# Moving three steps of a normalization by one slot, and writing a prefix sum as two wide products and a scan

**Trace summary.** One profiled execution on the slowest core, in us unless ns is written; L12 is line 12 of the kernel. 1 busy time (PEld: TensorE's weight loads), 2 busy tenths in 40 slices (PEclk: granted clock), 3 DMA queues, 4 the chain that ended last, 5 costly groups with the idle time before them and its releaser, 6 DMA issues.

```text
span 3133.1 us, 52665 instructions
## 1 busy us (share of the span) xinstructions
PE 2930.2 (94%) x14052; PEld 2183.5 (70%) x14052; DVE 1933.5 (62%) x7302; ACT 1640.6 (52%) x3235; POOL 872.6 (28%) x768
## 2 busy tenths in 40 slices
PE   7999799999999999999999999999999996999997
PEld 5888567677777676777776767777676664677775
DVE  3221577777777777777777777777777752233332
ACT  2210355556555555565555555655655553555554
POOL 0000111111122111111221111112211124787887
PEclk9999899999999999999999999999999998999998
DMA  5331400000000000000000000000000007899997
GB/s 168 138 107 65 159 20 17 24 16 16 16 18 21 16 19 22 16 16 16 19 20 16 22 19 16 16 16 20 19 16 25 13 14 194 208 217 217 212 217 151
DMA packets 145336, 200.23 MB, mean 64 GB/s; under 512 B 45808, under 2 KB 120944, under 8 KB 145136
## 3 DMA queue, kind: packets, MB, share of 16 engines
q1 hardware_dynamic: 80960, 164.06, 17.0%
q0 software_dynamic: 62592, 34.19, 7.8%
q10 hardware_dynamic: 1584, 0.15, 0.0%
HBM read 140.27 MB, written 59.94 MB: 64 GB/s over the span
## 4 chain that ended last, share of the span: by engine, by line
PE 69%; DVE 6%; ACT 5%; issue 4%; DMA 3%; DVEq 1%; SPq 1%; POOL 1%; ACTq 0%; POOLq 0%
PE bank L811 12%; PE bank L775 11%; PE bank L745 7%; PE bank L797 6%; PE bank L786 5%; PE bank L720 5%; PE bank L1377 5%; PE bank L740 5%; DMA wx<-wext 3%; DVE z_rest L995 2%; PE bank L694 2%; PE bank L691 2%; PE bank L681 2%; PE bank L683 1%; PE bank L682 1%
## 5 line engine op out<-in xcount | busy, mean ns | idle before, releaser
L866 ACT ACTIVATE a<-bank,ntau 111x221 f32<-111x221 f32 (+1 forms) x1024 | 397.3, 442 | 302.5 <-DVE ntau L1008 301.6
L811 PE MATMUL bank<-at_full,v_full 111*128 111x222 f32 (+1 forms) x2048 | 503.7, 369 | 11.5 <-ACT at_full L882 11.5
L882 ACT ACTIVATE at_full<-bank 111x442 f32<-111x442 f32 x512 | 275.6, 538 | 453.9 <-PE bank L797 453.7
L775 PE MATMUL bank<-k_full,q_only 128*111 128x222 f32 (+1 forms) x2048 | 489.6, 362 | 10.9 <-ACT a L866 10.9
L811 PEld LDWEIGHTS bank<-at_full,v_full 111*128 111x128 f32 (+1 forms) x2048 | 375.0, 196 | 162.0 <-issue 91.8
L992 DVE MAX8 cand<-bank 111x8 f32<-111x221 f32 (+1 forms) x1024 | 352.5, 386 | 209.3 <-PE bank L775 175.3
L1487 POOL DMA_INDIRECT out_T<-yrow,ids x264 | 407.1, 1542 | 131.5 <-issue 79.6
L775 PEld LDWEIGHTS bank<-k_full,q_only 128*111 128x111 f32 (+1 forms) x2048 | 360.4, 180 | 65.2 <-ACT a L866 30.3
L995 DVE MATCH_REPLACE8 z_rest<-cand,bank 111x221 f32<-111x221 f32 (+1 forms) x1024 | 380.3, 380 | 0.3 <-issue 0.3
L999 DVE MAX8 cand<-z_rest 111x8 f32<-111x221 f32 (+1 forms) x1024 | 354.7, 384 | 38.6 <-issue 0.9
L1090 POOL DMA_INDIRECT bins<-xrow,slot_i x256 | 349.0, 1363 | 87.1 <-issue 74.9
(11 more groups left out here) (175 smaller groups left out, 4239.4 us busy)
## 6 DMA issues: line engine op xcount, KB each, us to landing
wb<-wblk SPq DMA_DIRECT2D x88, 768.0 KB
raw<-in_xT SPq DMA_DIRECT2D x32, 792.0 KB, 5.5
xr<-bins SPq DMA_DIRECT2D x88, 216.0 KB, 2.8
h_scratch<-stage SPq DMA_DIRECT2D x8, 888.0 KB, 4.9
h_next<-h_scratch SPq DMA_DIRECT2D x32, 222.0 KB, 6.1
h_res<-h_scratch SPq DMA_DIRECT2D x32, 222.0 KB, 2.5
out_T<-brow SPq DMA_DIRECT2D x32, 222.0 KB
wblk<-wpack SPq DMA_DIRECT2D x9, 512.0 KB, 2.9
```

The lines of the kernel that those rows point to most:

```text
L775: last = nc.tensor.matmul(z[Z_BANK[u]][0:NI[c], c * TP:(c + 1) * TP], q_only[j][p][:, q0:q0 + NI[c]], k_full[p][:, b * TP:(b + 1) * TP], s ...
L811: last = nc.tensor.matmul(y[:, b * TP:(b + 1) * TP], v_full[0:n, b, jc, cols], at_full[u % 2][0:n, jc, :], start=u == 0 and jc == 0, stop= ...
L866: last = nc.scalar.activation(a[u % 2][0:NI[c], c, 0:T], z[Z_BANK[u]][0:NI[c], c * TP:c * TP + T], ACT.Relu, bias=ntau[0:NI[c], u, c:c + 1])
```

**Starting point.**

- time, median of 3 runs: 3138.05 us (3135.6 to 3144.44)
- the profiled execution's own time; its span: 3134.94 us; 3133.1 us
- PE / DVE / ACT / POOL busy over the span: 94% / 62% / 52% / 28%
- share of the chain that ended last: PE 69%, DVE 6%, ACT 5%
- window 440 to 2460 us: PE busy, granted clock: 1938.66 of 2020.00 us, 0.98
- POOL's reciprocal root `rs` of the second norm (L1072): 32 times, 1039 ns each
- DVE's multiplication of the second norm (L951), 500 to 2200 us: 24 times, 616 ns each

**Reference program.**

```python
# x: 64 sequences x 512 steps x 128 features
h = concat([patches(x, p) @ W_p.T + b_p + pos_p + scale_p for p in (8, 16, 32)])   # 221 tokens x 128
q, k, v = heads(layernorm(h) @ W_qkv)            # 8 heads of 64
h = h + (sparsemax(q @ k.T / 8) @ v) @ W_out + b_out
t = layernorm(h)                                 # the "second norm"
shared = sum(gelu(t @ sw1.T + sb1) @ sw2.T) + sb2.sum(0)     # 2 shared experts
probs = softmax(t @ gate_w.T + gate_b)           # 8 experts; the two likeliest of each token are used
routed = sum over the two: prob_e * (gelu(t @ rw1_e.T + rb1_e) @ rw2_e.T + rb2_e)
return h + shared + routed
```

**Change tried.** The second norm's variance product and its DVE step go from slot 5 to the end of slot 6; its scaling (spread2) from slot 7 to the end of slot 8; q of head pair 2 from slot 10 to 9; first shared expert block and gate logits from slot 9 to 10; Exp, softmax, ids and top-2 one slot later each. In the matrix `chosen` the order of columns becomes (choice, expert, chunk) with a fifth, zero column after the four chunks. A DVE scan with a 0/1 mask writes `earlier`, the running sums over the chunks, and the prefix product reads it shifted by one column. So eleven products become two of 80 columns, in slot 16, not 15.

```diff
@@ -117,17 +117,18 @@
 SLACK = 6
 
 
-SHARED = {2: [("q", 1, "h")], 3: [("mean2", 0, "f"), ("k", 1, "h")], 5: [("var2", 0, "f")],
-          6: [("v", (0, 0, 1), "h")], 7: [("spread2", 0, "f")], 8: [("v", (0, 1, 1), "h")],
-          9: [("up", 0, "f"), ("logits", 0, "f")], 10: [("q", 2, "h")], 11: [("xrow", 0, "f")],
+SHARED = {2: [("q", 1, "h")], 3: [("mean2", 0, "f"), ("k", 1, "h")],
+          6: [("v", (0, 0, 1), "h"), ("var2", 0, "f")], 8: [("v", (0, 1, 1), "h"), ("spread2", 0, "f")], 9: [("q", 2, "h")],
+          10: [("up", 0, "f"), ("logits", 0, "f")], 11: [("xrow", 0, "f")],
           12: [("k", 2, "h"), ("up", 1, "f")], 13: [("mean", 0, "n")], 14: [("up", 2, "f")],
-          15: [("prefix", 0, "f"), ("v", (1, 0, 1), "h")], 16: [("q", 3, "h"), ("up", 3, "f")],
-          17: [("var", 0, "n"), ("v", (1, 1, 1), "h")], 18: [("k", 3, "h"), ("up", 4, "f")], 19: [("spread", 0, "n")],
+          15: [("v", (1, 0, 1), "h")], 16: [("prefix", 0, "f"), ("q", 3, "h"), ("up", 3, "f")],
+          17: [("v", (1, 1, 1), "h"), ("var", 0, "n")], 18: [("k", 3, "h"), ("up", 4, "f")], 19: [("spread", 0, "n")],
           22: [("v", (0, 0, 0), "n"), ("up", 5, "f")], 24: [("v", (0, 1, 0), "n"), ("up", 6, "f")],
           26: [("q", 0, "n"), ("up", 7, "f")], 28: [("k", 0, "n")], 29: [("v", (1, 0, 0), "n")],
           31: [("v", (1, 1, 0), "n")], 33: [("base", 0, "f")]}
 UP_AT = {s: arg for s, v in SHARED.items() for what, arg, _ in v if what == "up"}
-EXP_AT, SOFTMAX_AT, TOP2_AT, IDS_AT = 10, 11, 13, 12
+EXP_AT, SOFTMAX_AT, TOP2_AT, IDS_AT = 11, 12, 14, 13
+CH = 5
 COMBINE_AT = 31
 
 
@@ -204,6 +205,7 @@
         rinv = sbuf("rinv", [IC, 32])
         seg = sbuf("seg", [IC, 32])
         mhalf = sbuf("mhalf", [IC, 4])
+        within = sbuf("within", [IC, NBIN * CH])
         worst = sbuf("worst", [IC, UNITS, 2])
         flag = sbuf("flag", [1, 1], I32)
 
@@ -289,6 +291,7 @@
                     nc.gpsimd.memset(mean_w[:], 1.0 / P)
                     nc.gpsimd.memset(seg[:], 1.0)
                     nc.gpsimd.memset(mhalf[:], -0.5)
+                    nc.gpsimd.memset(within[:], 1.0)
                     nc.gpsimd.memset(worst[:], 0.0)
                     nc.gpsimd.memset(ext[:], 0.0)
                     nc.gpsimd.memset(zrows[:], 0.0)
@@ -309,6 +312,8 @@
                         nc.gpsimd.memset(e_index[:, e:e + 3 * NEXP + 1:NEXP], float(e))
                     pool.drain()
                     nc.gpsimd.memset(seg[:, 0:17:16], 0.0)
+                    for c in (0, CH - 1):
+                        nc.gpsimd.memset(within[:, c:c + CH * (NBIN - 1) + 1:CH], 0.0)
                     for first_e in range(1, NEXP):
                         nc.gpsimd.memset(later[:, first_e * NEXP:first_e * NEXP + first_e], 1.0)
                     nc.gpsimd.affine_select(out=ident[:], in_=ident[:], compare_op=ALU.not_equal, fill=1.0,
@@ -514,7 +519,8 @@
             bigger = sb("bigger", [IC, 4, NEXP * NEXP])
             pairs = sb("pairs", [IC, 4, NEXP * NEXP])
             s_col, s_row, rank = (sb(n, [IC, 4, NEXP]) for n in ("s_col", "s_row", "rank"))
-            chosen = sb("chosen", [IC, 4 * NBIN], F32R)
+            chosen = sb("chosen", [IC, NBIN * CH], F32R)
+            earlier = sb("earlier", [IC, NBIN * CH + 2], F32R)
             place = sb("place", [IC, 4, NBIN])
             slot_f = sb("slot_f", [IC, 4 * TOP])
             slot_i = sb("slot_i", [IC, 4 * TOP], I32)
@@ -727,14 +733,9 @@
                 elif what == "prefix":
                     pe.wait_ge(chosen_done, body.at(1, f=1))
                     kw = {"skip_group_check": True}
-                    nc.tensor.matmul(sh[0:IC, 0:4 * NBIN], tri[:], chosen[:], start=True, stop=False, **kw)
-                    for c in range(3):
-                        one = chosen[:, c * NBIN:(c + 1) * NBIN]
-                        for d in range(c + 1, 4):
-                            nc.tensor.matmul(sh[0:IC, d * NBIN:(d + 1) * NBIN], ones[:], one, start=False, stop=False, **kw)
-                    for c in range(4):
-                        last = nc.tensor.matmul(sh[0:IC, 4 * NBIN:5 * NBIN], ones[:], chosen[:, c * NBIN:(c + 1) * NBIN],
-                                                start=False, stop=c == 3, **kw)
+                    nc.tensor.matmul(sh[0:IC, 0:NBIN * CH], tri[:], chosen[:], start=True, stop=False, **kw)
+                    last = nc.tensor.matmul(sh[0:IC, 0:NBIN * CH], ones[:], earlier[:, 0:NBIN * CH],
+                                            start=False, stop=True, **kw)
                 elif what in "qk":
                     cols = slice((what == "k") * 512 + arg * P, (what == "k") * 512 + (arg + 1) * P)
                     last = nc.tensor.matmul(sh[:, 0:NT], wqk[:, cols], x1[:], start=True, stop=True)
@@ -919,12 +920,13 @@
                                             ALU.subtract).then_inc(lg_done, 1)
                 elif what == "prefix":
                     dve.wait_ge(sh_done, done)
-                    nc.vector.tensor_tensor(place[:], sh[0:IC, 0:4 * NBIN].rearrange("p (c q) -> p c q", c=4),
+                    sums_of = sh[0:IC, 0:NBIN * CH].rearrange("p (q c) -> p q c", c=CH)
+                    nc.vector.tensor_tensor(place[:], sums_of[:, :, 0:4].rearrange("p q c -> p c q"),
                                             runb[:].unsqueeze(1).broadcast_to([IC, 4, NBIN]), ALU.add)
                     dve.drain()
-                    nc.vector.tensor_tensor(runb[:], runb[:], sh[0:IC, 4 * NBIN:5 * NBIN], ALU.add).then_inc(free, 1)
-                    nc.vector.tensor_tensor(place[:], place[:], chosen[:].bitcast(F32).rearrange("p (c q) -> p c q", c=4),
-                                            ALU.mult)
+                    nc.vector.tensor_tensor(runb[:], runb[:], sums_of[:, :, 4], ALU.add).then_inc(free, 1)
+                    nc.vector.tensor_tensor(place[:], place[:],
+                                            chosen[:].bitcast(F32).rearrange("p (q c) -> p c q", c=CH)[:, 0:4, :], ALU.mult)
                     dve.drain()
                     nc.vector.tensor_reduce(slot_f[:], place[:].rearrange("p c (k e) -> p (c k) e", k=TOP), AX.X, ALU.add)
                     dve.drain()
@@ -974,9 +976,12 @@
                 dve.drain()
                 nc.vector.tensor_tensor(rank[:], rank[:], e_index[:].rearrange("p (c e) -> p c e", c=4), ALU.add)
                 dve.drain()
-                by_choice = chosen[:].rearrange("p (c k e) -> p c k e", c=4, k=TOP)
+                by_choice = chosen[:].rearrange("p (k e c) -> p c k e", k=TOP, c=CH)[:, 0:4]
                 nc.vector.tensor_scalar(by_choice[:, :, 0], rank[:], 0.5, None, ALU.is_lt)
-                nc.vector.tensor_scalar(by_choice[:, :, 1], rank[:], 1.0, None, ALU.is_equal).then_inc(chosen_done, 1)
+                nc.vector.tensor_scalar(by_choice[:, :, 1], rank[:], 1.0, None, ALU.is_equal)
+                dve.drain()
+                nc.vector.tensor_tensor_scan(earlier[:, 1:NBIN * CH + 1], within[:], chosen[:].bitcast(F32), 0.0,
+                                             ALU.mult, ALU.add).then_inc(chosen_done, 1)
                 wait(dve, scattered, body.at(0, f=1) * 128)
                 nc.vector.scalar_tensor_tensor(out=xrow[:, :, CWC:CWC + NEXP], in0=rank[:], scalar=1.5, in1=pr[:],
                                                op0=ALU.is_lt, op1=ALU.mult)
@@ -1193,6 +1198,8 @@
                 def _(dve):
                     nc.vector.memset(at[:], 0.0)
                     nc.vector.memset(cand[:], 0.0)
+                    nc.vector.memset(chosen[:].bitcast(F32), 0.0)
+                    nc.vector.memset(earlier[:].bitcast(F32), 0.0)
                     for r in range(4):
                         nc.vector.memset(q_only[0][r][DH:P, :], 0.0)
                         nc.vector.memset(q_only[1][r][0:DH, :], 0.0)
```

**Forecast.** PE was taken to bound the middle stage, busy 96% of it; 2.65 us per body over 32 bodies gave 85 us, and after a little off for new waits 3062 us, range 3035 to 3112, faster by over 0.3% at 0.84.

**After the run.** The edit cost 1.4% of the run time.

The changed kernel takes 3182.17 us (median, 3178.3 to 3188.63), against 3136.82 us for the kernel before (now 4 runs); the ratio is 1.0142, with a 95% interval of 1.0116 to 1.0169. It is slower, where the forecast was 3062 us.

What follows compares the result with a forecast made beforehand.

Steps and rivals of the forecast that it cites:

- The sum: Per body: 0.5 + 1.7 - 0.3 + 0.75 = 2.65 us saved, times 32 bodies is 85 us.
- The wait in slot 5: PE's wait for the second norm's variance product: 1.9 us per body, to shrink by about 0.5 us to 1.4.
- The clock was to stay up behind slot 5: Full products follow the shorter wait, so the clock stays up in most bodies, giving back most of 1.7 us.
- POOL's root was to make PE wait 0.3 us in slot 8: DVE's variance step stands behind a threshold and POOL's 1.04 us follows, so PE waits some 0.3 us in slot 8.
- The forecast's case for a slower kernel: Late scaling: PE waits 2 us in slot 8, clock falls there and in slot 5, 3170 us; slower had 0.08.
- The two products of 80 columns were to save 0.75 us: Prefix sum on PE: eleven products take 1.35 us, two of 80 columns about 0.6, saving 0.75 us per body.
- The scan was to cost nothing: The scan, some 0.3 us on DVE, lies where PE is behind DVE, and costs nothing.
- 0.95 for the rest: Saving per body if the clock still falls in all: 0.5 - 0.3 + 0.75 = 0.95 us, 30 us, about 3108 us.

**Why the prediction was wrong.**

The main cause of the 1.4% is a wait that the forecast left out. The change puts the prefix sums into slot 16. In an even slot DVE does its shared work only behind the threshold of that slot, some 3 us, so the sums, ready at 1580.96 us, are read only from 1583.41 to 1583.88. Two products later PE wants the same PSUM bank, and stands still for 2.15 us in every body; behind that the clock falls in 22 of 27 bodies, which costs 1.56 us per body in the mean. A body in which the clock stays up grew from 67.74 to 69.51 us. With the prefix products put behind the two others of slot 16, and nothing else changed, the kernel took 3078.43 us instead of 3182.17; with PE's order kept and DVE reading the sums ahead of its threshold, 3078.95 us. Both took the wait away, and with it the fall of the clock.

Step by step:

- The sum had no price for the move of the prefix products from slot 15 to 16: this is the step that failed. The forecast asked what the change costs DVE (the scan "lies where PE is behind DVE, and costs nothing"), not when DVE comes to release the bank. Before, the sums were read right behind the threshold of slot 14 (1552.66 to 1553.13 us), and the next product in that bank started at 1554.58, so 1.45 us were to spare:

```profile
1552.66 0.22 DVE L922 TENSOR_TENSOR place<-bank,runb 111x64 f32<-111x64 f32 x1
1552.96 0.17 DVE L925 TENSOR_TENSOR runb<-runb,bank 111x16 f32<-111x16 f32 x1
...
1554.58 0.92 PE L740 MATMUL bank<-x,wqk 128*128 128x444 f32 x2
```

One slot later there is another threshold ahead of the read. The trace of before held all of this.
- The wait in slot 5 was to shrink from 1.9 to 1.4 us: it went from 1.93 to 1.38 us.
- The clock was to stay up behind slot 5, worth 1.7 us a body: right. The 1.38 us are followed by a clock of 1.00, and the clock had cost 1.61 us per body before (mean body 69.35 us, body at full clock 67.74 us). That the size fits is in part luck: 1.7 us is the loss behind the one wait that was read, while 10 of the 28 bodies lost nothing, 9 lost 1.7 us (69.4 us) and 9 lost 3.3 us (71.1 us). But the new wait of slot 16 brought the fall back, 1.56 us per body, so the changed kernel gained nothing from it.
- POOL's root was to make PE wait 0.3 us in slot 8, since DVE's step ahead of it stands behind a threshold: it did wait 0.30 us, but the reason given is not enough. With the same slots and the eleven products the step stands behind the same threshold, and PE hardly waits (0.96 us from the product ahead to the scaling, against 1.32 us in the changed kernel); what the rows show ahead of it in the changed kernel, and not in that one, is a gap of 0.44 us in DVE that nothing releases, and that gap was not tried by itself. The forecast's case for a slower kernel was a long wait there; the direction was thought of, but at the wrong product.
- The two products of 80 columns were to save 0.75 us: right with all slots as before, where two took 0.61 us and the eleven 1.35. That kernel took 3127.31 us against 3136.81, less than 0.74 us in each of 32 bodies; the clock fell in all of 28 bodies instead of 18, which fits the rest. In the new slots 0.55 us are saved: from the transposes ahead of them to q behind them, eleven took 1.39 us (1558.40 to 1559.79 in the kernel with the new slots and the old products) and two 0.84 us (1579.95 to 1580.79).
- The scan was to cost nothing: wrong by some 0.3 us. With the slots as before it ended 1.19 us ahead of the first product. In the new slots it ends at 1580.46 and the first product starts at 1580.60, 0.65 us behind the start of the transposes; without the scan it started 0.32 us behind them. But in the changed kernel neither the scan nor the shorter products decide anything, since PE reaches the wait earlier and waits longer: 2.15 us, against 1.53 us with the eleven products.

With the prefix products put last in slot 16 the mean body is 67.46 us, 1.89 us under the kernel before: 1.61 us from the clock and 0.28 us from all the rest, where the forecast had 0.95 for the rest. In that kernel the prefix has a new wait of 0.43 us, for q's bank. How the difference divides stays open: with DVE reading first that wait is not there, the first prefix product stands behind the scan as in the changed kernel, and the mean body is 67.49 us all the same.

A sentence of the Trainium skill bears on the wait: its page "PSUM — Partial Sum Buffer", under "PSUM bank collisions raise a hardware error", has semaphores guard PSUM by bank and quadrant, not by address. The kernel does it by whole bank, so 80 columns that DVE has not read hold up a product of 444; no run here shows what an overlap would do.

**What to carry to other kernels.**

When a product is moved within a software pipeline, follow its output buffer, not only its inputs: which engine releases it, what stands ahead of the release in that engine's own order, and who wants the buffer next. With two alternating banks the price falls on the product two places behind. A saving on an engine that then waits for another engine's fixed moment is worth nothing. A step that is free in one slot (here the scan) need not be free one slot later.

**What the runs showed of the hardware.**

- The same idle time of PE can cost its length or nearly twice that. The wait of 2.15 us of the changed kernel was followed by a clock of 1.00 in 5 of 27 bodies and by a fall in 22 (in the one shown 4.15 us at 0.59); most bodies with a fall took 71.20 us, those without 69.51. The wait of 1.93 us of the kernel before, with eight one-column products behind it, was followed by a fall in 18 of 28 bodies, and the same wait in the kernel with the new prefix form alone in 28 of 28. In the body of before at 1528 us the fall looks like this (window, length, busy, granted clock, DMA share, GB/s):

```profile
1526.55:1528.48 1.93, 0.01 (x2) 1.00 0.00 0
1528.48:1533.76 5.28, 5.28 (x23) 0.68 0.01 2
```

With 1.53 us (new slots, old products) the clock fell in 13 of 28 bodies. Behind the waits of 1.38 us between dense products it fell in none of the whole bodies of the four kernels that have them.
- A scan costs DVE about twice as much per element as an addition: 327 ns for 80 elements and 225 ns for 32 make 2.1 ns per element; additions and comparisons took 221 ns for 64 and 426 ns for 256, 1.07 ns per element. The Trainium skill, page "DVE: opcode table, instruction layouts, handler registers and perf-mode slots", section "Datapath and trigger behaviour", says that the built-in scan runs at half throughput; the rows agree.
- In the changed kernel and its four variants DVE has one or two gaps of 0.35 to 0.44 us in each body that nothing in the profile releases, and the kernel before has none of that length (only gaps of 0.27 us at the start of some thresholds, which all six kernels have). They stand at other instructions when a few instructions are added or taken away: inside a threshold in the changed kernel, between the two reads of the sums with the new slots and the old products. What makes them stays open.
